# A decoder layer on eight cores: second attention, new banks and a new order for the second tile's queries, a wait for GpSimd, and a bias addition moved

## Chip, cores and metric

The kernel runs on the 8 cores of one Trainium2 chip. Each core computes one of the 8 sequences of the batch by itself; nothing is exchanged between cores. The metric is the device time in microseconds (us) of the slowest core. The engines are named as in the profile: PE (TensorE, with PEld for its weight loads), DVE (VectorE), ACT (ScalarE), POOL (GpSimd), SP (SyncE, which issues the DMAs).

## Reference

Everything is float32, with 256 tokens, 256 features and 16 heads of 16 features per sequence. Cut to what matters:

```python
x = x + attn(layernorm(x))               # 16 heads, softmax, learned relative positions
x = x + xattn(layernorm(x), ctx_1024)    # the second attention
x = x + soft_moe(layernorm(x))           # 8 experts of 128 slots, hidden 1024, exact gelu

def xattn(q, kv):                        # kv: 120 context tokens
    qh = q @ Wq.T + bq
    kh = kv @ Wk.T + bk
    vh = kv @ Wv.T + bv
    s = (qh * 16**-0.5) @ kh.T           # per head
    m = max(s)
    e = exp(s - m)
    p = e / (exp(-m) * 0 + 1 + sum(e))   # "softmax plus one"
    return (p @ vh) @ Wp.T + bp
```

## The kernel before

The 256 tokens lie in two tiles of 128 partitions, t = 0 and t = 1. Each engine has one program written out by hand, and engines hand work over by counting semaphores, so the order of calls in each program is the order of execution. PSUM has eight banks; a bank that PE writes is not read by another engine at the same time, and the waits see to that.

The scores of both attentions go in numbered steps g. Steps 0 to 15 are the first attention. Steps 16 to 23 are the second: each takes four heads of one tile, steps 16 to 19 are tile 0 and 20 to 23 tile 1. One step passes these stations:

- PE `scores(g)`, two steps side by side in the two halves of the array;
- DVE `maximum(g)` (L861), the negated row maximum;
- ACT `exponentials(g)` (L564, L566), with the row sums as a by-product;
- POOL `one_and_zero(g)` (L395), the "plus one" of the denominator;
- DVE `inverse(g)` (L872, L874): an addition of denominator and sums, both in SBUF, then the reciprocal;
- POOL `normalise(g)` (L389), 128 x 480 values in SBUF times the inverse; three quarters of step 23 are done by ACT (`normalise_last`);
- PE `transpose_prob(g)` (L1301 in the second attention), four transposes into bank 2 or 3;
- DVE `copy_prob(g)` (L879), the transposed probabilities to SBUF; ACT does those of step 23 and of some steps of the first attention (L604).

`contexts(1, t, c)` (L1327) multiplies the probabilities of two steps with the values, `copy_ctx` (L909, DVE, tile 0) or `copy_last_ctx` (L580, ACT, tile 1) brings the result to SBUF, `projection(1, t)` (L1351) applies the output weights, and `residual(1, t)` (L885, DVE) adds it to `X[:, t]`, to which POOL's `add_bias(xbp, 1, t)` (L380) has added the output bias. Then comes the last layer norm (`statistics`, `scales` on POOL, L400, `centred`, `routed`) and the experts.

The queries of the second attention are made tile by tile: POOL `inverse_std(1, t)`, DVE `layer_norm(xn2, 1, t)` (L795), PE `normed_t(t)` (L1152, transposes into bank 5), DVE `copy_xt2(t)` (L915), PE `queries2(t)` (L1380), eight products in two chunks o of four. ACT adds the query bias of tile 0 (L587), DVE that of tile 1 (L922). Tile 0 has its two chunks in banks 5 and 0; tile 1 has both in bank 5, so DVE waits for both before it reads either. `contexts(1, 0, c)` accumulates in bank 4.

POOL's program around the change runs: `normalise(14)`, `inverse_std(1, 0)`, `normalise(15)`, `add_bias(xbp, 1, 0)`, `one_and_zero(16)`, `inverse_std(1, 1)`, `one_and_zero(17)`, `normalise(16)`, `add_bias(xbp, 1, 1)`, and so on to `normalise(23)`, `scales(0)`.

`fill_wait(n, bank)` and `keep_warm(n, bank)` are products of zeros on PE; the second argument of `transpose_prob(g, 4)` puts four of them ahead of the transposes.

Of the kernel before, what the change touches and what calls it, by code (L numbers as in the profile page):

```python
# [19 lines left out]
P = 128  # L20
# [3 lines left out]
C = D // P  # L24
T = S // P
# [102 lines left out]
def decoder_layer(nc, a, out):  # L128
    ctx = ExitStack()
    psum = ctx.enter_context(nc.psum_tensor("banks", [P, 8, 512], F32))  # L130
    bank = [psum[:, i, :] for i in range(8)]
# [69 lines left out]
    xbq, xbk, xbv, xbp = (part[n] for n in ("xbq", "xbk", "xbv", "xbp"))  # L201
# [41 lines left out]
    eps_done, rstd_done, xn_ready = sems("eps_done rstd_done xn_ready")  # L243
# [55 lines left out]

    def query_bank(t, o):  # L300

        return bank[(5, 0)[o]][:, :P] if t == 0 else bank[5][:, o * P:(o + 1) * P]

    def context_bank(layer, t, c=0):

# [18 lines left out]
    with ctx, nc.Block() as block:  # L324
# [41 lines left out]
        def _(pool):  # L366
# [6 lines left out]
            def inverse_std(layer, t):  # L373
                pool.wait_ge(eps_done, layer * T + t + 1)
                nc.gpsimd.tensor_tensor(rstd[:, layer, t:t + 1], var_eps[:, layer, t:t + 1], minus_half[:, 0:1], ALU.pow).then_inc(rstd_done, 1)

            def add_bias(bias, layer, t):

                pool.wait_ge(xn_ready, layer * T + t + 1)
                nc.gpsimd.tensor_tensor(X[:, t, :], X[:, t, :], bias, ALU.add).then_inc(bias_ready, 1)  # L380

            def normalise(g):

                pool.wait_ge(rsum_ready, g + 1)
                groups, size = (2, S) if g < PAIRS else (GH, SK)

                own = slice(LAST_BY_ACT if g == STEPS - 1 else 0, groups)
                rows = prob[:, g % ROWS, :groups * size].rearrange("p (s j) -> p s j", s=groups)[:, own]
                nc.gpsimd.tensor_tensor(rows, rows, along(rsum[:, g % ROWS, own], "p (s a) -> p s a", (P, own.stop - own.start, size), a=1),  # L389
                                        ALU.mult).then_inc(norm_ready, 1)  # L390
# [6 lines left out]
            def scales(t):  # L397

                pool.wait_ge(eps_done, 2 * T + t + 1)
                nc.gpsimd.tensor_tensor(powers[:, t], moments[:, t], exponents[:], ALU.pow).then_inc(root_ready, 1)  # L400
# [62 lines left out]
            normalise(13)  # L463
            normalise(14)
            inverse_std(1, 0)
            normalise(15)
            pool.wait_ge(xq_in, DMA)
            add_bias(xbp, 1, 0)
# [1 line left out]
            inverse_std(1, 1)  # L470
            one_and_zero(17)
            normalise(16)
            add_bias(xbp, 1, 1)
            one_and_zero(18)
            normalise(17)
            one_and_zero(19)
# [7 lines left out]
            one_and_zero(23)  # L484
            normalise(22)
            normalise(23)
            scales(0)
            scales(1)
            split_xn3(0)
# [291 lines left out]
        def _(dve):  # L781
# [76 lines left out]
            def maximum(g):  # L858
                groups, size = (2, S) if g < PAIRS else (GH, SK)
                dve.wait_ge(s_psum, g + 1)  # L860
                nc.vector.tensor_reduce(neg_max[:, g % ROWS, :groups], score_bank(g)[:, :groups * size].rearrange("p (s j) -> p s j", s=groups),  # L861
                                        AX.X, ALU.max, negate=True).then_inc(max_ready, 1)

            def inverse(g):
                r = g % ROWS
                dve.wait_ge(exp_ready, g + 1)
                if g < PAIRS:
                    nc.vector.reciprocal(rsum[:, r, :2], sums[:, r, :2]).then_inc(rsum_ready, 1)  # L868
                else:

                    dve.wait_ge(one_ready, g - PAIRS + 1)
                    nc.vector.tensor_tensor(den[:, r, :], den[:, r, :], sums[:, r, :], ALU.add)  # L872
                    dve.drain()
                    nc.vector.reciprocal(rsum[:, r, :], den[:, r, :]).then_inc(rsum_ready, 1)  # L874

            def copy_prob(g):
                dve.wait_ge(pt_psum, g + 1)
                to, transposed = prob_places(g)
                nc.vector.tensor_copy(to, transposed).then_inc(pt_ready, 1)  # L879
# [37 lines left out]
            def queries2():  # L917

                dve.wait_ge(bias_scaled, 2)
                for c in range(C):  # L920
                    dve.wait_ge(q2_psum, 2 * C)
                    nc.vector.tensor_scalar(qt2[:, c, P:], query_bank(1, c), SCALE, xbq_scaled[:, c:c + 1], ALU.mult, ALU.add).then_inc(q2_ready_dve, 1)  # L922

            def split_xt3(t):
# [84 lines left out]
            maximum(19)  # L1009
            copy_xt2(1)  # L1010
            inverse(17)
            copy_prob(16)
            queries2()
            inverse(18)
            copy_prob(17)
            maximum(20)
            inverse(19)
            maximum(21)
            maximum(22)
# [114 lines left out]
        def _(pe):  # L1134
# [151 lines left out]
            def transpose_prob(g, fillers=0):  # L1286
                if g >= RING:
                    copied_probs(g - RING + 1)
                fill_wait(fillers, bank[2 + g % 2])
                pe.wait_ge(norm_ready, g + 1)  # L1290
                if g == STEPS - 1:
                    pe.wait_ge(norm_ready_act, 1)
                to = bank[2 + g % 2]
                if g < PAIRS:
                    to = to.rearrange("p (t h s i) -> p t s h i", t=T, h=H, s=2)
                    for s in range(2):
                        for t in range(T):
                            m = nc.tensor.transpose(to[:, t, s, :, :], prob[:, g % ROWS, s * S + t * P:s * S + (t + 1) * P], ident)  # L1298
                else:
                    for h in range(GH):  # L1300
                        m = nc.tensor.transpose(to[0:SK, h * P:(h + 1) * P], prob[:, g % ROWS, h * SK:(h + 1) * SK], ident)  # L1301
                m.then_inc(pt_psum, 1)

            def contexts(layer, t, c, part=0, parts=1):


                if layer == 0:
                    if t == 0:
                        pe.wait_ge(slot_lo, 1)
                    copied_probs(PAIRS // T * t + PAIRS // T // parts * (part + 1))  # L1310
                else:
                    copied_probs(PAIRS + STEPS2 // T * t + STEPS2 // T // C * (c + 1))
                    if t == 0:
                        pe.wait_ge(ctx_ready_dve, 1)
                size = P // parts
                cols = slice(t * P + part * size, t * P + (part + 1) * size)
                key_tiles = T if layer == 0 else 1
                for par in range(2):
                    for k in range(key_tiles):
                        for q in range(4):  # L1320
                            rows, h = slice(q * 2 * HD, (q + 1) * 2 * HD), c * HC + 2 * q + par
                            features = slice(c * P + rows.start, c * P + rows.stop)
                            if layer == 0:
                                values, probs = vz[:, k, par, features], prob_t[:, t, k, h, part * size:(part + 1) * size]
                            else:
                                values, probs = vz2[:, par, features], prob_t2[:, h, cols]
                            m = nc.tensor.matmul(context_bank(layer, t, c)[rows, c, cols], values, probs, start=(par == 0 and k == 0),  # L1327
                                                 stop=(par == 1 and k == key_tiles - 1), tile_position=(0, q * 2 * HD))
                if (c == C - 1 or (layer, t) == (1, T - 1)) and part == parts - 1:
                    m.then_inc(ctx_psum, 1)  # L1330
# [37 lines left out]
            def normed_t(t):  # L1368
                pe.wait_ge(xn_ready, T + t + 1)
                if t:  # L1370
                    pe.wait_ge(q2_ready, C)
                transpose_tile(bank[5], xn2, t).then_inc(xt2_psum, 1)

            def queries2(t):
                pe.wait_ge(xt2_ready, t + 1)
                if t == 0:
                    pe.wait_ge(exp_ready, 13)
                for o in range(C):
                    for c in range(C):
                        m = nc.tensor.matmul(query_bank(t, o), xwq[:, c, o * P:(o + 1) * P], xt2[:, c, t * P:(t + 1) * P],  # L1380
                                             start=(c == 0), stop=(c == C - 1))
                    m.then_inc(q2_psum, 1)
# [78 lines left out]
            copied_probs(PAIRS)  # L1461
            fill_wait(8, bank[3])
            normed_t(1)
            transpose_prob(16)
            queries2(1)
            transpose_prob(17)
            pe.wait_ge(q2_ready_dve, 1)
            scores(20)
            scores(21)
            contexts(1, 0, 0)  # L1470
            pe.wait_ge(q2_ready_dve, C)
            scores(22)
            scores(23)
            transpose_prob(18, 4)
            transpose_prob(19)
            transpose_prob(20, 4)
            contexts(1, 0, 1)
# [171 lines left out]
```

## Time and profile before

| what | value |
|---|---|
| three timed runs | 167.77, 169.13, 171.86 us; median 169.13 us |
| profiled execution | 168.0 us |
| its span on the slowest core (core 2) | 166.2 us; the other cores 164.3 to 165.7 us |
| busy PE, DVE, ACT, POOL | 153.8, 99.1, 108.7, 84.9 us |
| mean granted clock of core 2 | 0.990 |

The time of an execution holds some 1.8 us beside the span. The busy shares are averages over the whole layer; the change lies in the second attention, which takes the stretch from about 56 to 86 us of the span, and there the order of waits says more than a share.

### The profile page before, as it was taken

To read this page: it belongs to the slowest core of one execution; us is meant where nothing else is said; L and a number is where in the kernel's file an instruction comes from. 1 tells how busy PE (TensorE), PEld (TensorE's weight loads), DVE (VectorE), ACT (ScalarE), POOL (GpSimd) and SP (SyncE) were. 2 spreads that over 40 slices of the span, in tenths; PEclk is the share of its full clock that TensorE was granted. 3 is DMA by queue.
4 is the path that set the end of the run, shared out by engine and by line. 5 is a ranking of instruction groups with operands and counts; after the bars stand their busy time and mean duration, and the time that the engine had idled before them with its cause. 6 is when DMAs were issued, how large, how long until landed. Compare 5 with 4: busy or idle time off the path is not lost.

```text
span 166.2 us, 4030 instructions; the slowest of 8 cores (164.3 to 166.2 us)
## 1 busy us (share of the span) xinstructions
PE 153.8 (93%) x1560; PEld 133.5 (80%) x1560; DVE 99.1 (60%) x228; ACT 108.7 (65%) x339; POOL 84.9 (51%) x76
## 2 busy tenths in 40 slices
PE   7599999999999888797889999999999999999993
PEld 7389766867768764565589899999999999999992
DVE  4356976359558959898755859376543342514352
ACT  3258766889736558688325990999958768785700
POOL 4268325984845703766241005980659376493800
PEclk9879999999999999999999999999999999999999
DMA  5899999800000007999992000000599994000001
GB/s 92 228 285 308 323 320 311 261 22 4 4 0 0 4 2 183 304 274 298 307 342 74 0 0 0 4 0 0 154 349 246 318 319 139 0 0 4 0 0 63
DMA packets 13842, 23.02 MB, mean 138 GB/s; under 512 B 768, under 2 KB 10880, under 8 KB 13696
## 3 DMA queue, kind: packets, MB, share of 16 engines
q1 hardware_dynamic: 13824, 22.77, 44.6%
q8 instruction: 12, 0.20, 0.5%
q14 instruction: 6, 0.05, 0.1%
HBM read 22.51 MB, written 0.26 MB: 137 GB/s over the span
## 4 chain that ended last, share of the span: by engine, by line
PE 61%; DVE 14%; ACT 12%; issue 4%; DMA 3%; DVEq 2%; POOL 2%; SPq 1%
PE banks L1564 13%; PE banks L113 8%; PE banks L114 8%; PE banks L115 8%; PE banks L1238 6%; PE banks L1298 4%; DMA queries<-in_queries 3%; ACT col_prob L713 3%; DVE neg_max L861 3%; PE banks L1327 2%; PE banks L1164 2%; DVE w_split_hi L1080 1%; ACT row_exp L735 1%; ACT log L719 1%; ACT banks L768 1%
## 5 line engine op out<-in xcount | busy, mean ns | idle before, releaser
L389 POOL TENSOR_TENSOR prob<-prob,rsum 128x512 f32<-128x512 f32 (+2 forms) x24 | 23.8, 1000 | 17.7 <-DVE rsum L868 15.4
L566 ACT ACTIVATE prob<-banks,neg_max 128x256 f32<-128x256 f32 (+1 forms) x64 | 26.1, 431 | 6.8 <-DVE neg_max L861 6.3
L500 POOL TENSOR_TENSOR w_split_lo<-early_w,w_split_hi 128x2048 fp32r<-128x2048 f32 x4 | 19.1, 4788 | 19.1 <-DVE w_split_hi L1080 13.9
L1086 DVE TENSOR_TENSOR hid_lo<-banks,hid_hi 128x512 fp32r<-128x512 f32 x16 | 11.1, 692 | 24.7 <-ACT hid_hi L773 24.7
L500 POOL TENSOR_TENSOR w_split_lo<-late_w,w_split_hi 128x2048 fp32r<-128x2048 f32 x4 | 18.4, 4591 | 13.2 <-ACT w_split_hi L778 13.2
L768 ACT ACTIVATE banks<-banks,lasting 128x128 f32<-128x128 f32 x64 | 17.8, 344 | 3.0 <-PE banks L1564 2.7
L113 PE MATMUL banks<-w_split_hi,hid_hi 128*128 128x256 f32 x64 | 18.7, 292 | 0.5 <-DVE hid_lo L1086 0.5
L115 PE MATMUL banks<-w_split_lo,hid_hi 128*128 128x256 f32 x64 | 18.1, 283 | 0.0
L114 PE MATMUL banks<-w_split_hi,hid_lo 128*128 128x256 f32 x64 | 18.1, 283 | 0.0
L861 DVE TENSOR_REDUCE neg_max<-banks 128x2 f32<-128x512 f32 (+1 forms) x24 | 15.6, 672 | 3.9 <-PE banks L1238 2.9
L1564 PE MATMUL banks<-inp,early_w 128*128 128x128 f32 x128 | 14.9, 275 | 0.0
L1564 PE MATMUL banks<-inp,late_w 128*128 128x128 f32 x128 | 14.9, 275 | 0.0
L1564 PEld LDWEIGHTS banks<-inp,late_w 128*128 128x128 f32 x128 | 14.6, 192 | 0.0
L1564 PEld LDWEIGHTS banks<-inp,early_w 128*128 128x128 f32 x128 | 14.6, 192 | 0.0
L566 ACT ACTIVATION_READ_ACCUMULATOR prob<-banks,neg_max 128x1 f32 x64 | 14.0, 219 | 0.0
L113 PEld LDWEIGHTS banks<-w_split_hi,hid_hi 128*128 128x128 f32 x64 | 12.3, 192 | 0.6 <-DVE hid_lo L1086 0.6
L114 PEld LDWEIGHTS banks<-w_split_hi,hid_lo 128*128 128x128 f32 x64 | 12.3, 192 | 0.0
L115 PEld LDWEIGHTS banks<-w_split_lo,hid_hi 128*128 128x128 f32 x64 | 12.2, 191 | 0.0
L879 DVE COPY prob_t<-banks 128x512 f32<-128x512 f32 (+1 forms) x17 | 11.4, 682 | 0.4 <-PE banks L1298 0.2
L1238 PE MATMUL banks<-kt,q_by_head 64*32 64x256 f32 x128 | 10.9, 388 | 0.3 <-DVE kt_swapped L851 0.3
L1238 PE MATMUL banks<-kt_swapped,q_by_head 64*32 64x256 f32 x128 | 10.5, 388 | 0.0
L113 PE MATMUL banks<-rel_hi,q_by_pos_hi 128*128 128x256 f32 x32 | 10.5, 328 | 0.0
(172 smaller groups left out, 390.8 us busy)
## 6 DMA issues: line engine op xcount, KB each, us to landing
early_w<-in_w SPq DMA_DIRECT2D x8, 1024.0 KB, 12.7
late_w<-in_w SPq DMA_DIRECT2D x8, 1024.0 KB, 15.4
slot_emb<-in_slot_embeds SPq DMA_DIRECT2D x1, 1024.0 KB, 14.0
b<-in_b SPq DMA_DIRECT2D x1, 1024.0 KB, 7.3
cross_kv<-in_cross_kv SPq DMA_DIRECT2D x1, 641.0 KB, 9.4
cross_q<-in_cross_q SPq DMA_DIRECT2D x1, 641.0 KB, 10.7
queries<-in_queries SPq DMA_DIRECT2D x1, 384.0 KB, 5.7
values<-in_values SPq DMA_DIRECT2D x1, 384.0 KB, 6.9
```

The costliest lines, as they stand in the source:

```text
L113: nc.tensor.matmul(out, a.hi, b.hi, start=start, stop=False)
L114: nc.tensor.matmul(out, a.lo, b.hi, start=False, stop=False)
L115: return nc.tensor.matmul(out, a.hi, b.lo, start=False, stop=stop)
L389: nc.gpsimd.tensor_tensor(rows, rows, along(rsum[:, g % ROWS, own], "p (s a) -> p s a", (P, own.stop - own.start, size), a=1), ALU.mult).t ...
L500: nc.gpsimd.tensor_tensor(part.lo[:], w2_of(e), part[:].hi_value(), ALU.subtract).then_inc(w2_lo, 1)
L566: m = nc.scalar.activation(prob[:, r, s * size:(s + 1) * size], score_bank(g)[:, s * size:(s + 1) * size], ACT.Exp, bias=neg_max[:, r, s:s ...
L768: m = nc.scalar.activation(hidden[:, k, :], hidden[:, k, :], ACT.Gelu, bias=b1[:, e, n * HK // 2 + k:n * HK // 2 + k + 1])
L861: nc.vector.tensor_reduce(neg_max[:, g % ROWS, :groups], score_bank(g)[:, :groups * size].rearrange("p (s j) -> p s j", s=groups), AX.X, A ...
L879: nc.vector.tensor_copy(to, transposed).then_inc(pt_ready, 1)
L1086: nc.vector.tensor_tensor(part.lo, hidden_bank(e, n), part.hi_value(), ALU.subtract).then_inc(h_lo, 1)
L1238: m = nc.tensor.matmul(score_bank(g)[rows, s * S:(s + 1) * S], q_by_head[features, chunk, n].rearrange("p h i -> p (h i)"), keys[features, ...
L1564: m = nc.tensor.matmul(bank[4 + (2 * e + n) % 4][:, k % 4 * P:(k % 4 + 1) * P], w1_of(e)[:, c, k * P:(k + 1) * P], inp[:, c, e * SLOTS:(e ...
```

## The change

Four edits, all on the second attention. (1) The two chunks of tile 1's queries go to banks 4 and 5, and DVE waits for each chunk by itself. (2) PE makes these queries ahead of `transpose_prob(16)`; `transpose_prob(17)` goes behind the scores of steps 20 and 21, the first contexts behind those of 22 and 23, and the four zero products ahead of `transpose_prob(18)` go; DVE does the query bias ahead of `copy_prob(16)` and `maximum(20)` ahead of `copy_prob(17)`. (3) POOL waits for the normalised rows of tile 0 ahead of `normalise(15)`. (4) POOL's addition of the output bias for tile 1 goes behind `normalise(23)`.

```diff
     def query_bank(t, o):
-        return bank[(5, 0)[o]][:, :P] if t == 0 else bank[5][:, o * P:(o + 1) * P]
+        return bank[(5, 0)[o]][:, :P] if t == 0 else bank[4 + o][:, :P]
...
             inverse_std(1, 0)
+            pool.wait_ge(xn_ready, T + 1)
             normalise(15)
             pool.wait_ge(xq_in, DMA)
             add_bias(xbp, 1, 0)
...
             one_and_zero(17)
             normalise(16)
-            add_bias(xbp, 1, 1)
             one_and_zero(18)
...
             normalise(23)
+            add_bias(xbp, 1, 1)
             scales(0)
...
                 for c in range(C):
-                    dve.wait_ge(q2_psum, 2 * C)
+                    dve.wait_ge(q2_psum, C + c + 1)
                     nc.vector.tensor_scalar(qt2[:, c, P:], query_bank(1, c), SCALE, xbq_scaled[:, c:c + 1], ALU.mult, ALU.add).then_inc(q2_ready_dve, 1)
...
             inverse(17)
+            queries2()
             copy_prob(16)
-            queries2()
             inverse(18)
+            maximum(20)
             copy_prob(17)
-            maximum(20)
             inverse(19)
...
             normed_t(1)
+            queries2(1)
             transpose_prob(16)
-            queries2(1)
-            transpose_prob(17)
             pe.wait_ge(q2_ready_dve, 1)
             scores(20)
             scores(21)
-            contexts(1, 0, 0)
+            transpose_prob(17)
             pe.wait_ge(q2_ready_dve, C)
             scores(22)
             scores(23)
-            transpose_prob(18, 4)
+            contexts(1, 0, 0)
+            transpose_prob(18)
             transpose_prob(19)
             transpose_prob(20, 4)
             contexts(1, 0, 1)
```

## Rows read from the trace of the kernel before

**Rows 1.** The page of the profile, its first line.
```profile
span 166.2 us, 4030 instructions; the slowest of 8 cores (164.3 to 166.2 us)
```

**Rows 2.** The chain of waits from 56 us: start us, us, what.
```profile
56.05 1.28 DVE xn L795
...
59.14 1.13 PE banks L1380 x8
...
62.35 1.07 DVE neg_max L861 x2
```

**Rows 3.** Timeline of POOL: start us, us, what, in brackets the idle time before.
```profile
56.13 1.04 POOL L389 TENSOR_TENSOR prob<-prob,rsum 128x512 f32<-128x512 f32 x1
...
66.89 0.63 POOL L380 TENSOR_TENSOR x_res<-x_res,cross_q 128x256 f32<-128x256 f32 x1
...
67.88 0.99 POOL L389 TENSOR_TENSOR prob<-prob,rsum 128x480 f32<-128x480 f32 x1 [0.19 <-DVE rsum L874]
...
80.55 0.88 POOL L400 TENSOR_TENSOR powers<-moments,exponents 128x2 f32<-128x2 f32 x1 [2.32 <-DVE moments L791]
```

**Rows 4.** Timeline of DVE from 57 to 71 us.
```profile
57.24 0.86 DVE L939 SCALAR_TENSOR_TENSOR slot_t_lo<-banks,lasting,slot_t_hi 128x256 fp32r<-128x256 f32 x2
...
65.70 0.38 DVE L795 TENSOR_SCALAR xn<-x_res,mean_var,rstd 128x256 f32<-128x256 f32 x1
...
66.61 0.43 DVE L915 COPY xt<-banks 128x256 f32<-128x256 f32 x1
66.95 0.58 DVE L872 TENSOR_TENSOR den<-den,sums 128x4 f32<-128x4 f32 x1
...
67.74 0.69 DVE L879 COPY prob_t<-banks 120x512 f32<-120x512 f32 x1
68.70 0.61 DVE L922 TENSOR_SCALAR qt<-banks,xbqs 128x128 f32<-128x128 f32 x2 [0.27 <-PE banks L1380]
69.23 0.15 DVE L872 TENSOR_TENSOR den<-den,sums 128x4 f32<-128x4 f32 x1
...
70.67 0.66 DVE L861 TENSOR_REDUCE neg_max<-banks 128x4 f32<-128x480 f32 x1 [0.31 <-PE banks L1275]
```

**Rows 5.** Timeline of ACT: its two first instructions behind a wait for queries and scores.
```profile
59.92 0.75 ACT L587 ACTIVATE qt<-banks,xbqs 128x128 f32<-128x128 f32 x2 [0.21 <-PE banks L1380]
...
71.36 0.21 ACT L564 ACTIVATE exp_neg_max<-neg_max 128x4 f32<-128x4 f32 x1 [2.38 <-DVE neg_max L861]
```

**Rows 6.** Timeline of PE, second attention.
```profile
67.53 1.06 PE L1380 MATMUL banks<-xt,cross_q 128*128 128x128 f32 x8
69.01 0.62 PE L1301 MATMUL banks<-consts,prob 128*120 128x128 f32 x4 [0.41 <-POOL prob L389]
69.56 1.08 PE L1275 MATMUL banks<-k_by_head,qt 64*128 64x480 f32 x4
...
76.77 1.13 PE L1351 MATMUL banks<-cross_q,ctx_t 128*128 128x256 f32 x4
...
80.87 1.14 PE L1351 MATMUL banks<-cross_q,ctx_t 128*128 128x256 f32 x4
```

**Rows 7.** Timeline of DVE from 75 to 83 us.
```profile
75.97 0.15 DVE L872 TENSOR_TENSOR den<-den,sums 128x4 f32<-128x4 f32 x1
...
76.29 0.42 DVE L909 COPY ctx_t<-banks 128x256 f32<-128x256 f32 x1
...
78.99 0.41 DVE L885 TENSOR_TENSOR x_res<-banks,x_res 128x256 f32<-128x256 f32 x1
...
82.31 0.42 DVE L885 TENSOR_TENSOR x_res<-banks,x_res 128x256 f32<-128x256 f32 x1
```

**Rows 8.** Stretches: window, its us, busy us (instructions) of PE, PEld, DVE, ACT, POOL, granted clock, DMA share, GB/s.
```profile
4.00:8.00 4.00, 1.96 (x13) 1.32 (x13) 1.60 (x7) 0.74 (x2) 1.22 (x2) 0.92 0.86 215
8.00:12.00 4.00, 4.00 (x15) 3.28 (x16) 1.92 (x4) 1.98 (x7) 2.59 (x2) 0.66 0.95 294
...
66.00:69.00 3.00, 1.96 (x14) 1.58 (x15) 2.65 (x8) 2.98 (x19) 2.81 (x5) 1.00 0.98 344
```

## Prediction

> **What bounds the kernel now.** I read the chain of waits first, then the timelines of the four engines side by side from 52 to 90 us, then the stretches for the granted clock. The span is 166.2 us of the profiled execution's 168.0 [rows 1]. The change lies wholly between 56 and 86 us. From there to the end the chain runs through DVE, ACT and PE, and no transfer stands on it, so I take a microsecond saved ahead of the last layer norm as a microsecond saved at the end. The transfers of later experts start on the end of the first attention's contexts or on expert outputs, so they move along.
>
> Two places matter. The first is the chain's row of the normalised rows of tile 0: 1.28 us [rows 2], where the same instruction for tile 1 takes 0.38 [rows 4]. Beside the long one POOL runs `normalise(15)` from 56.13 to 57.17 [rows 3]; the DVE row ends 0.16 later. DVE stood still until POOL was through. All eight cores show the same. The second is ACT: 2.38 us idle until 71.36 [rows 5]. It waits for `maximum(20)` at 70.67, and that for the scores at 69.56 [rows 4, 6], which PE issues only behind the transposes of step 17 at 69.01; these waited for POOL's `normalise(17)`, 67.88 to 68.87 [rows 3]. So the first work on tile 1 stands in line behind a division for tile 0.
>
> **Edit 3, the wait on POOL.** The normalised rows should take 0.38 in place of 1.28: 0.90 us. Behind them on DVE stand `split_slots(2)`, a copy, and `copy_xt2(0)`, which lets PE start the queries at 59.14 [rows 2]; all are back to back and move up. Behind the wait on POOL are `normalise(15)` and the first bias addition. `normalise(15)` starts near 56.5 instead of 56.13 and ends 0.37 later; its transposes come behind those of the rows and of a slot pair on PE, by my count at about 57.7, so the delay is covered by about 0.1 and costs up to 0.37 if that cover is gone. The DVE work that now lies beside it reads PSUM: `split_slots(2)` ran at 0.43 each while POOL added a bias [rows 4], so I charge nothing. Term: 0.9, bounds 0 (the long row has another cause) and 0.9. The chain is then PE and DVE without a gap to the maxima at 62.35 [rows 2], and all of it moves.
>
> The Trainium skill (SBUF — State Buffer, Who interferes with whom) states that DVE in its fast two-port mode and GpSimd hold the shared ports exclusively, the first to issue winning. The long row agrees in size, though DVE's row begins 0.08 us ahead of POOL's. If the order of the rows decided, POOL would have waited and the edit would save nothing; that is a rival below.
>
> **Edits 1 and 2, the order around tile 1's queries.** I replay the stretch in the time of the old trace (0.9 comes off afterwards), with 0.1 us for a hand-over, as between the end of the queries at 68.59 and DVE's start at 68.70 [rows 4, 6].
>
> `copy_xt2(1)` ends at 67.04 [rows 4]. PE starts the queries at 67.14 instead of 67.53. On tile 0 ACT read the first chunk 0.78 us after PE's start [rows 2, 5], so DVE takes the first chunk at 67.92 and the second, ready with the eighth product (1.06) plus 0.1, at about 68.35; it is free at 68.66. PE meanwhile does the transposes of step 16, 68.2 to 68.8 (0.62, the next work can be issued after some 0.46), and the scores of 20 and 21 at 68.66, which end at 69.74 (1.08) [rows 6]. That is 0.90 earlier than 69.56.
>
> Now DVE decides. Before, it copied step 16 at 67.74, in time that was otherwise empty, and inverted step 18 at 69.23 [rows 4]. Now it waits some 0.5 us for the first chunk, does the copy of 16 at 68.92 (0.69, some 0.6 until the next may start) and the inverse of 18 at 69.53: 0.30 later than before. `maximum(20)` follows at 69.85, against 70.67: 0.82 earlier. ACT starts step 20 at 70.53 against 71.36, and from then on has its four steps without a gap, provided that `maximum(21)`, which stands behind the copy of 17 and the inverse of 19 and ends at 71.99, is in time for ACT at 71.98. It just is.
>
> But the copy of 17 was only moved, and DVE is from 68.9 on without a gap. With 0.6 for a maximum or a copy and 0.32 for an inverse (start to start in these rows) I come to `inverse(22)` at 75.55, against 75.97 [rows 7]: 0.42 won, where ACT wins 0.82. Behind it `copy_ctx(1, 0)` goes at 75.87 (76.29), the projection at 76.35 (76.77) for 1.13, transposes of 22 end at 77.92, their copy at 78.7, and `residual(1, 0)` starts at 78.65, against 78.99 [rows 6, 7]: 0.34. The last layer norm of tile 0 follows on DVE and POOL, and `residual(1, 1)` stands behind it on DVE: 81.97 for 82.31 [rows 7]. Tile 1's own way is faster: step 23 comes out of ACT 0.76 earlier, its projection, which ended at 82.01 [rows 6], near 81.2, and waits for DVE. So of ACT's 0.82 only 0.34 arrive. Bounds: 0.82 if DVE has more slack than I give it, and -0.30 if the later inverse of 18 is passed on.
>
> The four zero products taken out cost PE 0.5 us while it waited anyway: nothing. The second bank costs nothing: bank 4 is filled by contexts only behind the wait for both chunks.
>
> **Edit 4, the bias.** At 66.89 the addition runs 0.63 [rows 3] and DVE's 128 x 4 addition of step 17 takes 0.58 beside it instead of 0.15 [rows 3, 4]. The 0.43 are gained on `inverse(17)`, but then DVE waits for the query chunk anyway, and PE no longer stands behind `normalise(17)`: nothing on the path. In its new place the addition runs near 77.5 to 78.1, with `scales(0)` queued behind it; POOL was idle for 2.32 us before that [rows 3], and `residual(1, 1)` needs it at 82 only. Without that cover it would cost 0.63.
>
> **Sum.** 0.9 + 0.34 = 1.24: 168.0 becomes 166.8. The four executions known of the kernel (167.77, 168.0, 169.13, 171.86) have 168.0 and 169.13 in their middle, a mean of 168.6, and the median of the runs shown is 0.5 above that; from 168.6 I forecast **167.4 us**. A difference under about 2% can't be told from no change on this kernel.
>
> **Rivals.**
> - ACT's gain arrives whole: 0.9 + 0.82 = 1.7, so 166.9. For it: the chain names ACT's wait. Against: DVE's queue as counted above. Chance 0.15.
> - DVE hands on its late inverse: 0.9 - 0.3 = 0.6, 168.0. For it: everything behind step 18 is in one order on DVE. Against: the 0.31 and 0.27 us of idle time [rows 4] that the new order takes back. Chance 0.10.
> - The wait does not do what it says, and the rows stay at 1.28: 0.34, so 168.3. Chance 0.05.
> - Slower, by one mechanism: an addition of `inverse(g+1)` stands still while POOL's `normalise(g)` reads SBUF, as at 66.95. In my replay `normalise` of 18, 19, 20 and 21 ends at about 71.0, 72.5, 74.05 and 75.5, and the next addition comes at 71.02, 72.56, 74.05 and 75.55: side by side. If POOL starts later, each costs up to 0.43, four 1.72; from three on the gain of 1.24 is gone, with four it is 0.5 slower, 169.1. Against: at 75.97 the addition came that closely behind a division and took 0.15 [rows 7]. Chance 0.05. The Trainium skill (the same section) has this as a rule: a DVE instruction with two SBUF inputs contends with a GpSimd instruction that reads SBUF. The row at 66.95 agrees.
> - PE's clock falls in its new pauses. In the first microseconds PE was busy 1.96 of 4 us and the granted clock then was 0.66, part of it at 1.2 GHz; at 66 to 69 us it was busy 1.96 of 3 at 1.00 [rows 8]. In the replay PE pauses 0.4 and 0.55 us near 72.3 and 73.1 without the four zero products. Some 5 us of PE work on the way to the experts would double: 172.4. Chance 0.03.
>
> **How the numbers follow.** The forecast has the remaining 0.62. The range goes from the lowest run less the largest gain, 167.77 - 1.7 = 166.0, rounded out to 165.9, to the slower rival's 169.1; only the clock's case and scatter of the executions lie outside. Faster by over 2% needs less than 165.75, which no case reaches without scatter: 0.08. Slower by over 2% is the clock's case and scatter: 0.05. The rest, 0.87, is within 2%.
>
> **What would show it.** In the changed profile: the normalised rows of tile 0 at about 0.4 us, and `normalise(15)` behind them; the queries of tile 1 right behind their copy; ACT's wait before step 20 down from 2.38 to about 1.6; DVE without a gap from the copy of 16 to `inverse(22)`; `residual(1, 1)` 1.2 us earlier, and about 0.2 us or more after PE's last projection. I am wrong if DVE has gaps there, if additions of an inverse take more than 0.2, or if ACT waits again at step 21.

## The result, and the profile after

The changed kernel takes **167.27 us** (median of 20 runs), the old one 168.51 us (median of 20). The ratio of the two is 0.9942, with a 95% interval of 0.9921 to 0.9963: 0.98 us less, between 0.62 and 1.33. That is within 2%. The forecast was 167.4 us and 1.24 us less. The ratio leaves out slow executions, such as the one of the changed kernel at 183.23 us, in which the four cores of one die ran at mean clocks of 0.82 to 0.92; so it differs from the two medians, which lie 1.24 us apart. That this is the forecast to the digit is chance.

The profiled execution took 167.2 us; its slowest core, core 1, spans 165.4 us. That core reached the second attention later than core 2 of the old profile, so I count both from the first residual addition of the first attention. In the chain of waits of the old kernel that is this row:

```profile
53.95 0.42 DVE x_res L885
```

In the changed kernel (lines behind the new wait are one higher) DVE's timeline on core 1 has it at 54.70. The rows that answer to [rows 4, 7]:

```profile
54.70 0.42 DVE L886 TENSOR_TENSOR x_res<-banks,x_res 128x256 f32<-128x256 f32 x1
...
56.80 0.42 DVE L796 TENSOR_SCALAR xn<-x_res,mean_var,rstd 128x256 f32<-128x256 f32 x1
...
66.85 0.15 DVE L873 TENSOR_TENSOR den<-den,sums 128x4 f32<-128x4 f32 x1
...
67.81 0.73 DVE L923 TENSOR_SCALAR qt<-banks,xbqs 128x128 f32<-128x128 f32 x2 [0.56 <-PE banks L1381]
68.62 0.69 DVE L880 COPY prob_t<-banks 120x512 f32<-120x512 f32 x1
69.23 0.15 DVE L873 TENSOR_TENSOR den<-den,sums 128x4 f32<-128x4 f32 x1
...
69.62 0.66 DVE L862 TENSOR_REDUCE neg_max<-banks 128x4 f32<-128x480 f32 x1
...
75.23 0.15 DVE L873 TENSOR_TENSOR den<-den,sums 128x4 f32<-128x4 f32 x1
...
76.34 0.39 DVE L873 TENSOR_TENSOR den<-den,sums 128x4 f32<-128x4 f32 x1 [0.35 <-ACT prob L567]
...
78.26 0.41 DVE L886 TENSOR_TENSOR x_res<-banks,x_res 128x256 f32<-128x256 f32 x1
...
81.58 0.42 DVE L886 TENSOR_TENSOR x_res<-banks,x_res 128x256 f32<-128x256 f32 x1
```

POOL on the same core, for [rows 3]:

```profile
57.29 1.04 POOL L389 TENSOR_TENSOR prob<-prob,rsum 128x512 f32<-128x512 f32 x1 [0.53 <-DVE xn L796]
...
75.72 0.99 POOL L389 TENSOR_TENSOR prob<-prob,rsum 128x480 f32<-128x480 f32 x1 [0.35 <-DVE rsum L875]
...
77.40 0.64 POOL L380 TENSOR_TENSOR x_res<-x_res,cross_q 128x256 f32<-128x256 f32 x1
79.82 0.88 POOL L400 TENSOR_TENSOR powers<-moments,exponents 128x2 f32<-128x2 f32 x1 [1.78 <-DVE moments L792]
```

PE, for [rows 6], and the first instruction of ACT for step 20, for [rows 5]:

```profile
58.48 0.63 PE L1299 MATMUL banks<-consts,prob 128*128 128x128 f32 x4 [0.30 <-POOL prob L389]
59.03 1.13 PE L1381 MATMUL banks<-xt,cross_q 128*128 128x128 f32 x8
...
66.99 1.16 PE L1381 MATMUL banks<-xt,cross_q 128*128 128x128 f32 x8 [0.52 <-DVE xt L916]
67.98 0.60 PE L1302 MATMUL banks<-consts,prob 128*120 128x128 f32 x4
68.51 1.07 PE L1276 MATMUL banks<-k_by_head,qt 64*128 64x480 f32 x4
...
80.09 1.14 PE L1352 MATMUL banks<-cross_q,ctx_t 128*128 128x256 f32 x4
```

```profile
70.31 0.21 ACT L565 ACTIVATE exp_neg_max<-neg_max 128x4 f32<-128x4 f32 x1 [1.43 <-DVE neg_max L862]
```

What the reader is to see, each start counted from the first residual (us; the last column is the sum of the prediction's terms up to that point):

| start of | before | after | gained | forecast |
|---|---|---|---|---|
| queries of tile 0, PE | 5.19 | 4.33 | 0.86 | 0.90 |
| scores of steps 20 and 21, PE | 15.61 | 13.81 | 1.80 | 1.80 |
| inverse of step 18, DVE | 15.28 | 14.53 | 0.75 | 0.60 |
| maximum of step 20, DVE | 16.72 | 14.92 | 1.80 | 1.72 |
| step 20 on ACT | 17.41 | 15.61 | 1.80 | 1.73 |
| inverse of step 22, DVE | 22.02 | 20.53 | 1.49 | 1.32 |
| residual of tile 0, DVE | 25.04 | 23.56 | 1.48 | 1.24 |
| residual of tile 1, DVE | 28.36 | 26.88 | 1.48 | 1.24 |

The normalised rows take 0.42 us, and POOL's division stands behind them. ACT and PE win 1.80, of which DVE passes on 1.49. So this core has 1.48 us more, and yet the timed runs show 0.98. The missing half lies on other cores. The spans and granted clocks of all cores give the hint: cores 2, 4 and 5 have mean clocks of 0.988, 0.978 and 0.987. (Cores 1 and 6 are low too, but in the first 12 us, as some cores of the old kernel [rows 8].) On these three the stretch to the residual of tile 0 is 25.16 or 25.17 us, not 23.55: longer than before the change. Here is PE's timeline on core 2, from the zero products to the second pair of scores of tile 1:

```profile
61.79 1.11 PE L1144 MATMUL banks<-zeros_rounded 128*128 128x128 f32 x8
63.62 0.44 PE L1153 MATMUL banks<-consts,xn 128*128 128x128 f32 x2 [0.73 <-DVE xn L796]
64.58 1.52 PE L1381 MATMUL banks<-xt,cross_q 128*128 128x128 f32 x8 [0.52 <-DVE xt L916]
65.89 1.06 PE L1302 MATMUL banks<-consts,prob 128*120 128x128 f32 x4
66.88 1.93 PE L1276 MATMUL banks<-k_by_head,qt 64*128 64x480 f32 x4
```

and the same core in stretches of 1 us (columns as in [rows 8]):

```profile
63.00:64.00 1.00, 0.38 (x2) 0.20 (x2) 0.93 (x4) 1.00 (x8) 0.84 (x3) 1.00 0.87 324
64.00:65.00 1.00, 0.48 (x4) 0.42 (x4) 0.77 (x4) 1.00 (x8) 0.64 (x3) 1.00 0.94 299
65.00:66.00 1.00, 1.00 (x8) 1.00 (x7) 0.35 (x1) 1.00 (x9) 1.00 (x2) 0.61 0.88 250
66.00:67.00 1.00, 1.00 (x7) 0.66 (x5) 0.36 (x2) 0.47 (x4) 0.08 (x1) 0.50 1.00 294
...
68.00:69.00 1.00, 1.00 (x6) 0.26 (x3) 0.16 (x2) 0.00 (x0) 0.91 (x1) 0.68 0.83 245
```

The granted clock falls to 0.50, which is 1.2 GHz, behind PE's pauses of 0.73 and 0.52 us around the transposes of tile 1's rows. The scores, 1.07 us on core 1, take 1.93, and the queries 1.52 instead of 1.16. The work on which the whole second tile waits is done in part at half speed.

### The profile page after: what moved, and what is told of

It is laid out like the page before. It is cut to its first block, busy times and chain, and to the rows that moved or that the text cites. A ratio compares the mean times of both kernels' runs of the same rounds, so it can differ in the third digit from the quotient of the medians.

```text
span 165.4 us, 4023 instructions; the slowest of 8 cores (163.0 to 165.4 us)
## 1 busy us (share of the span) xinstructions
PE 154.2 (93%) x1556; PEld 133.4 (81%) x1556; DVE 98.5 (60%) x228; ACT 109.0 (66%) x339; POOL 85.0 (51%) x76
## 3 DMA queue, kind: packets, MB, share of 16 engines
q1 hardware_dynamic: 13824, 22.77, 44.6%
## 4 chain that ended last, share of the span: by engine, by line
PE 64%; DVE 12%; ACT 10%; issue 4%; DMA 3%; DVEq 2%; POOL 2%; SPq 1%; POOLq 0%
PE banks L1565 13%; PE banks L113 9%; PE banks L114 8%; PE banks L115 8%; PE banks L1239 6%; PE banks L1299 4%; DMA queries<-in_queries 3%; PE banks L1165 3%; DVE neg_max L862 3%; ACT col_prob L714 3%; PE banks L1197 2%; PE banks L1328 2%; DVE w_split_hi L1081 1%; ACT row_exp L736 1%; ACT log L720 1%
```

## The experiments

Two theories stood against each other on where 0.5 us of the 1.48 went: the **clock** (on any execution some core falls, and the slowest of eight sets the time) and **scatter** (the profile's core was a good one). Beside that, each edit's own share was open.

**1. The wait alone.** The old kernel with

```diff
             inverse_std(1, 0)
+            pool.wait_ge(xn_ready, T + 1)
             normalise(15)
```

> The old kernel with edit 3 alone, GpSimd's wait for the normalised rows. By the steps of the prediction the rows of tile 0 take about 0.4 us instead of 1.28, the queries of tile 0 and everything behind them come 0.86 us earlier counted from the first residual addition, and nothing else moves: from the first residual of the first attention to the first of the second 24.2 us instead of 25.04, a ratio of about 0.995 with all clocks alike. Rival 1: the wait only shifts the delay to the transposes of step 15, and less than 0.4 us arrives. Rival 2, the clock: in the changed kernel the granted clock fell to 0.5 at 64 to 69 us on three of eight cores, which then needed 25.17 us for that stretch; if the closer order of the first half is what brings the fall, some cores here show it too, and if the new order of the queries brings it, none does.

Measured: ratio 0.9925 (0.9894 to 0.9956). Seven cores take 24.18 to 24.20 us between the first residuals, 0.85 less. DVE's timeline of one of them has the rows at their short length:

```profile
54.13 0.42 DVE L796 TENSOR_SCALAR xn<-x_res,mean_var,rstd 128x256 f32<-128x256 f32 x1
```

The eighth core fell to 0.50 and took 25.18. So edit 3 is worth its 0.85 us by itself, and a fall can come with it alone.

**2. The queries alone.** The changed kernel without the wait, and with the bias addition where it was:

```diff
-            pool.wait_ge(xn_ready, T + 1)
             normalise(15)
...
             normalise(16)
+            add_bias(xbp, 1, 1)
...
             normalise(23)
-            add_bias(xbp, 1, 1)
```

> The changed kernel with edits 3 and 4 undone: the new banks and order of tile 1's queries alone. By the prediction 0.34 us, by the profile of the changed kernel 0.62 us between the first residuals of the two attentions: 24.4 us instead of 25.04 on cores whose clock holds, ratio 0.996 to 0.998. The bias addition stays where it was, so the 128 x 4 addition of step 17 takes 0.58 us, which should cost nothing. Rival: the new order saves nothing without the moved bias, 25.0 us. Clock: cores with a fall at 64 to 69 us lose about 1.6 us; if the fall comes from the new order it is seen here, if it comes from the first half's change it is not.

Measured: ratio 0.9991 (0.9954 to 1.0027). Six cores take 24.40 or 24.41 us (0.64 less), two fell and took 26.01 and 26.03. The stretch got shorter and the time did not. With experiment 1 the shares add up: 0.85 + 0.64 = 1.49, against 1.48 for all edits. On the cores that kept their clock, nothing is left for edit 4.

**3. Both pauses filled.** The changed kernel with

```diff
-            fill_wait(8, bank[3])
+            fill_wait(13, bank[3])
             normed_t(1)
+            fill_wait(3, bank[3])
             queries2(1)
```

> The changed kernel with 13 zero products instead of 8 ahead of the transposes of tile 1's rows and 3 more ahead of its queries; they lie in the two pauses of PE there, 0.73 and 0.52 us. Clock theory: the falls of the granted clock at 64 to 69 us go, all cores take 23.55 us between the first residuals, and the ratio to the kernel before goes from 0.994 to about 0.991. Rival (the falls depend on something else, or the difference between 1.48 us in the profile and 0.98 us in the times is scatter): as many cores as before show 25.2 us, ratio 0.994. Rival 2: the extra products delay the transposes, up to 0.3 us more in that stretch.

Measured: ratio 0.9877 (0.9828 to 0.9926), median 166.14 us. All eight cores take 23.53 to 23.56 us, none falls there. The clock theory holds, and the products delay nothing.

**4. No zero products there.** The changed kernel without `fill_wait(8, bank[3])`.

> The changed kernel without the eight zero products ahead of the transposes of tile 1's rows. Clock theory: PE then pauses 1.8 us instead of 0.73 there, the granted clock falls on more than three of the eight cores, most need about 25.2 us between the first residuals of the two attentions, and the ratio goes up to 1.00. Rival (the pauses don't matter): 23.55 us on as many cores as with the products, ratio 0.994.

Measured: ratio 1.0007 (0.9969 to 1.0045). PE's pause there grew to 1.97 to 2.05 us. Seven of eight cores fell, with 25.3 to 26.7 us between the residuals; the one that did not took 23.72. The whole gain of the change can be lost in this one pause.

**5. PE's first pauses filled too.** On top of experiment 3:

```diff
-WARM = 10
+WARM = 12
...
                 transpose_tile(bank[2 * t], xn, t).then_inc(xt_psum, 1)
+                keep_warm((1, 4)[t], bank[1])
```

> The kernel with filled pauses (13 and 3 zero products around the transposes of tile 1's rows) and zero products in PE's first pauses too: 12 instead of 10 at the start, 1 and 4 behind the transposes of the two tiles' rows, ahead of the wait for the query weights. Clock theory: the low clocks of 0.986 to 0.99 that remain (8 of 48 cores with filled pauses) come from the stretch 8 to 12 us, where the granted clock was 0.59 to 0.66 on the cores concerned; with these pauses filled no core is under 0.99, the first residual comes at 52 to 53 us everywhere, and the ratio to the kernel before falls to about 0.982. Rival: the first stretch is set by the transfers, and the cores differ there for other reasons than the clock: ratio as with filled pauses, about 0.988 to 0.991. Cost side: the products can delay the row transposes by up to 0.3 us.

Measured: ratio 0.9913 (0.9879 to 0.9947), median 166.24 us. In its six runs no core's mean clock is under 0.9925, so the low clocks of the first 12 us are gone. But the time is no shorter than in experiment 3: cores that kept their clock span 163.6 us on average instead of 163.3, and in the profile one core (7) came to the first residual at 55.07 with its clock at 1.00, the others at 52.1 to 52.7. PE stood still on it for 2.09 us until 27.99, with nothing in the profile that it waited for; the slowest core of the changed kernel's profile has such a stop of 0.84 us until 29.43. Where these stops come from stays open.

**6. The copy of step 22 on ScalarE.** On top of experiment 5:

```diff
-ACT_COPIES = (1, 2, 3, 11, 13, 15, 23)
+ACT_COPIES = (1, 2, 3, 11, 13, 15, 22, 23)
...
             normalise_last()
+            copy_prob(22)
             copy_prob(23)
...
             copy_prob(21)
-            copy_prob(22)
             residual(1, 0)
```

> As the kernel with the warm start, and in addition ScalarE instead of VectorE copies the transposed probabilities of step 22, in a stretch where it is idle. If VectorE's queue is what keeps the gain of ScalarE from arriving, the first residual of the second attention starts right behind the projection, 22.8 us after the first residual of the first attention instead of 23.55, and the second, now bound by PE's last projection, 26.6 instead of 26.88: 0.28 us less at the end. Rival: the copy was no limit, the first residual stays at 23.5; or ScalarE's copy delays that of step 23, and the second residual comes later than 26.88.

Measured: 22.76 us to the first residual on all cores and 26.63 to the second; ratio 0.9910 (0.9887 to 0.9933). DVE's timeline on core 1, where the first residual of the first attention is at 52.59:

```profile
75.35 0.42 DVE L887 TENSOR_TENSOR x_res<-banks,x_res 128x256 f32<-128x256 f32 x1
...
79.22 0.42 DVE L887 TENSOR_TENSOR x_res<-banks,x_res 128x256 f32<-128x256 f32 x1 [0.46 <-PE banks L1353]
```

One copy less in DVE's queue brings tile 0's residual 0.79 us forward. Tile 1's comes 0.25 earlier, and DVE now stands idle for PE's last projection. That is the order of limits that the prediction gave, as far as these two residuals show it.

**7. Four zero products back.** The changed kernel with `transpose_prob(18, 4)`.

> The changed kernel with the four zero products back ahead of the transposes of step 18. By the prediction they cost nothing, as PE waits there anyway: 23.55 us between the first residuals on cores whose clock holds. Rival: they stand in front of transposes that are already due (step 18 follows its contexts without a gap now) and cost up to 0.5 us, 24.05. The clock at 64 to 69 us lies ahead of them and should not change: some cores fall, as in the changed kernel.

Measured in one execution: 23.81 to 23.83 us on seven cores, 0.27 more than without; the eighth fell (25.45). DVE on core 3 shows the mechanism, a gap ahead of the copy of step 18 that the changed kernel does not have:

```profile
71.13 0.69 DVE L880 COPY prob_t<-banks 120x512 f32<-120x512 f32 x1 [0.19 <-PE banks L1302]
```

Taking them out was worth 0.27 us in the new order, where DVE comes to this copy sooner.

**8. The changed kernel again**, on the chip of experiments 5 to 7.

> The changed kernel as it is, once more, on the chip of the other runs of this call. Ratio to the kernel before 0.994, with 0.992 to 0.996 as found; in the profile 23.55 us between the first residuals on cores whose clock holds, 25.17 on those whose clock falls at 64 to 69 us, one to four of eight.

Measured: ratio 0.9953 (0.9925 to 0.9982). Three of eight cores fell (25.13 to 25.17 us), five took 23.54 or 23.55. Over its 12 runs, 12 of 96 cores had a mean clock under 0.983, which in the profiles of the kernels that keep the eight products goes with two falls, one at the start and one here; of the old kernel's 96 that ran beside it none had.

**9. The old kernel with both pauses filled** (13 and 3 products, the three ahead of the transposes of step 16).

> The old kernel with 13 and 3 zero products in the same two pauses (the three now ahead of the transposes of step 16). No core of the old kernel's profile showed a fall at 64 to 69 us. If falls there are an effect of the change, the products do nothing here: 25.04 us between the first residuals on all cores, ratio 1.00. If the old kernel has them in other executions as well, or if its time depends on something else that the products alter, it gets faster, ratio 0.99 to 0.995.

Measured: ratio 0.9983 (0.9967 to 0.9999); 25.02 to 25.06 us on all cores. In the runs 9 of 64 cores are under a mean clock of 0.9925, against 44 of 144 without the products. So the old kernel seems to lose something in this pause as well in some executions, but no profile shows it falling there, and the gain is only 0.2%, at the edge of its interval; the changed one loses about 0.4% or more (0.9942 and 0.9953 without, 0.9877 to 0.9913 in the five variants with the first pause filled).

**10 and 11. Which pause.** The changed kernel with 13 products ahead of the transposes and none behind (10), and with 8 and 3 (11).

> The changed kernel with 13 zero products ahead of the transposes of tile 1's rows, and none behind them: only the first pause is filled. If the first pause (0.73 us) brings the falls of the clock, there are none, 23.55 us on all cores, few cores under a mean clock of 0.983, ratio 0.988 to 0.992. If it takes the second pause (0.52 us, ahead of the queries), one to four cores still show 25.2 us.

> The changed kernel with 8 zero products ahead of the transposes of tile 1's rows as before and 3 behind them: only the second pause is filled. If the second pause brings the falls, there are none, 23.55 us on all cores. If it is the first, one to four cores still show 25.2 us. If it is their sum, either filling alone removes most of them.

Measured: with the first pause filled ratio 0.9901 (0.9871 to 0.9931), no core falls, 23.54 to 23.57 us. With the second filled 0.9971 (0.9946 to 0.9997), and five of eight cores fall (25.16 to 25.19). PE in experiment 10, core 3, then in experiment 11, core 7:

```profile
62.33 1.67 PE L1144 MATMUL banks<-zeros_rounded 128*128 128x128 f32 x13
64.17 0.44 PE L1153 MATMUL banks<-consts,xn 128*128 128x128 f32 x2 [0.17 <-DVE xn L796]
65.13 1.16 PE L1381 MATMUL banks<-xt,cross_q 128*128 128x128 f32 x8 [0.52 <-DVE xt L916]
```

```profile
61.80 1.11 PE L1144 MATMUL banks<-zeros_rounded 128*128 128x128 f32 x8
63.64 0.44 PE L1153 MATMUL banks<-consts,xn 128*128 128x128 f32 x2 [0.73 <-DVE xn L796]
63.83 0.53 PE L1144 MATMUL banks<-zeros_rounded 128*128 128x128 f32 x3
64.59 1.59 PE L1381 MATMUL banks<-xt,cross_q 128*128 128x128 f32 x8 [0.23 <-DVE xt L916]
```

In the one the 0.52 us pause is there and the queries take 1.16; in the other the 0.73 us pause is there and they take 1.59. The pause in front of the transposes decides: the intervals of the two ratios, measured against the same runs of the old kernel, do not touch. The five products shorten that pause and give PE more work ahead of it; these runs do not separate the two.

**12. Both pauses filled and the copy on ScalarE**, without the products at the start.

> The changed kernel with both pauses filled (13 and 3) and the copy of step 22 on ScalarE, without products at the start: 22.76 us to the first and 26.63 to the second residual on all cores. 0.24 us less than with the pauses filled alone, ratio to the kernel before 0.986 to 0.990. Rival: the time is set by the cores whose clock falls in the first 12 us, and the 0.24 us are lost in their scatter: 0.988 to 0.991.

Measured: 22.75 to 22.77 and 26.62 to 26.64 us on all cores; ratio 0.9908 (0.9886 to 0.9931). The 0.25 us are in the profile and are lost in the scatter of the times: no variant with the first pause filled can be told from another (0.9877 to 0.9913). All of them come out ahead of the changed kernel in both of its measurements (0.9942, 0.9953), though some of the intervals touch, and ahead of the old one. The simplest is experiment 10, five more zero products.

## Why the prediction came out, step by step

**The time** lies within the range and 0.13 us from the forecast, but partly by two errors that cancel: the stretch won 1.48 us where I had 1.24, and the clock took about 0.5 back (an estimate: 1.48 less 0.98). With the first pause filled in both kernels (experiments 9 and 10, the same chip) the ratios are 0.9983 and 0.9901, about 1.4 us apart, close to the 1.48 of the stretch, though experiment 10 has only a few runs.

**Edit 3** went as forecast: 0.86 us of 0.90, as the rows took 0.42 and not 0.38; experiment 1 shows it alone. The delay of `normalise(15)` did cost something on PE, 0.30 us idle ahead of its transposes, covered by DVE's copies as the queries still started 0.86 earlier. The rival that the wait does nothing fell. The Trainium skill's rule (SBUF — State Buffer, Who interferes with whom) of an exclusive lock on the shared ports agrees with the 1.28 against 0.42 us. Its clause that the first to issue wins is not settled by these rows, which had DVE ahead.

**Edits 1 and 2**: the mechanism was right and its size too small, 0.34 forecast, 0.62 to 0.64 measured, inside the bounds I gave. The mis-sized term is the replay of DVE's queue: the inverse of 18 came 0.19 us earlier than I had it (hand-overs of 0.05 and 0.04 us, where I had 0.1, and the next transposes issued 0.99, not 1.06, behind the queries' start) and the maximum of 20, which also waits for its scores, 0.12. From there to the inverse of 22 my rounded durations make another 0.09, and the way on to the residual 0.07: 0.28 in all. That the copies in DVE's queue hold back the first residual is shown by experiment 6.

**The four zero products** were a step that failed: "nothing", as PE "waited anyway". The old trace has no wait there. POOL had the values of step 18 ready at 70.70, and PE, then DVE, show no gap:

```profile
72.14 0.66 PE L1143 MATMUL banks<-zeros_rounded 128*128 128x128 f32 x4
72.64 1.05 PE L1301 MATMUL banks<-consts,prob 128*120 128x128 f32 x8
```

```profile
73.30 0.69 DVE L879 COPY prob_t<-banks 120x512 f32<-120x512 f32 x1
```

By these rows they were free in the old order because DVE came to this copy no sooner: it stood behind the inverse of step 20, which waits for ACT. In the new order DVE is there earlier, and they cost 0.27 us (experiment 7). My sum was right without them, the sentence was not.

**Edit 4** gave nothing on the path, as said (experiments 1 and 2 add up without it), though the addition of step 17 went from 0.58 to 0.15 us.

**The rival of blocked additions** did not come: steps 18 to 22 took 0.15 to 0.18 us. Step 23 was hit: its addition took 0.39 and ended at 76.73, POOL's division at 76.71, off the path.

**The rival of the clock** I gave 3%, in the wrong place and at the wrong price. I looked at the pauses that the change makes, behind the scores; the fall came from an old pause ahead of the transposes of tile 1's rows, on three of eight cores, and cost 1.6 us, not 5. The view that misled me was a single profile of the old kernel with 1.00 on all cores there. Its runs have cores under a mean clock of 0.9925 about as often as those of the changed kernel: 44 of 144, and 36 of 96 beside experiment 8, against 42 of 152 and 25 of 96. But such a mean can come from a fall at the start as well, so it does not show where the clock fell. What differs plainly is the price. In the old order of the queries the one fall in a profile (experiment 1) cost 0.99 us, 25.18 instead of 24.19; in the new order it costs 1.6.

What stays open: why the same pause brings a fall on one core and not on the next, and whether it does so more often in the changed kernel. The profiles with this pause at 0.73 us show 0 of 8 cores for the old kernel, 1 with the wait alone, 2 with the queries alone, and 1 to 5 with all edits (the changed kernel twice, experiments 7 and 11), too few to decide it.

## What to carry to other kernels

A gain of one engine is only as large as the queue behind it lets through: replay the order of the engine that serves both, here DVE, before adding up the idle time of another. With eight cores and a time set by the slowest, look at the clock of every core over many runs before calling a pause of PE harmless; by the ratios, a few zero products in the pause were worth more than half as much as the change. Zero products are free only as long as nobody waits for the work behind them, and a reordering can change that.

## What the runs showed of the hardware

A pause of 0.73 us with 1.1 us of zero products ahead of it brought the granted clock to 0.50 on one to five of eight cores in each of six profiles with an edit of this change, and on none in the old kernel's; it differed from core to core and run to run. With the pause at 0.17 us it happened on none of 40 cores in five profiles of the changed order. A fall cost 1.6 us in the new order of the queries and 0.99 the one time it was seen in the old; without the zero products it cost 1.6 to 3.0, counted from that kernel's undisturbed core. An undisturbed core takes 23.53 to 23.57 us for this stretch in the six profiles of the changed order with eight products or more there and nothing else altered in the stretch: the two of the changed kernel and those of experiments 3, 5, 10 and 11.
